# One layer of attention and mixture of experts: V is weighed three beats behind the scores instead of two

**Profile.** One profiled execution on the slowest core, in us unless ns is written; L12 is line 12 of the kernel. 1 busy time (PEld: TensorE's weight loads), 2 busy tenths in 40 slices (PEclk: granted clock), 3 DMA queues, 4 the chain that ended last, 5 costly groups with the idle time before them and its releaser, 6 DMA issues.

```text
span 735.1 us, 12199 instructions
## 1 busy us (share of the span) xinstructions
PE 701.0 (95%) x4349; PEld 439.6 (60%) x4349; DVE 419.5 (57%) x771; ACT 435.3 (59%) x594; POOL 169.8 (23%) x174
## 2 busy tenths in 40 slices
PE   4999979999999999999998999998999999999994
PEld 3777623333333333333387888887777777778883
DVE  2899873464646455464665634663333333445895
ACT  3554469999999999999945643111222222332256
POOL 0536021111000000000009521144232233206730
PEclk9999979999999999999999999999999999999998
DMA  8145958675767576575358116019945545425673
GB/s 314 62 150 167 193 162 233 113 112 99 129 99 128 92 121 95 101 110 95 93 124 323 58 58 214 1 42 366 343 165 172 163 161 165 144 87 154 194 226 128
DMA packets 56492, 109.46 MB, mean 149 GB/s; under 512 B 11568, under 2 KB 21424, under 8 KB 56432
## 3 DMA queue, kind: packets, MB, share of 16 engines
q1 hardware_dynamic: 40736, 70.89, 40.3%
q0 software_dynamic: 7216, 23.86, 11.0%
q10 hardware_dynamic: 8480, 13.91, 5.0%
HBM read 72.19 MB, written 31.98 MB: 142 GB/s over the span
## 4 chain that ended last, share of the span: by engine, by line
PE 74%; ACT 8%; DMA 6%; issue 5%; DVE 5%; SPq 1%; POOL 1%; ACTq 0%; POOLq 0%; DVEq 0%
PE out_ps L916 13%; PE bank L1755 11%; PE ring L899 11%; PE acc L466 10%; PE bank L1626 9%; ACT prob L784 6%; PE bank L1765 6%; PE bank L1671 4%; PE bank L1586 3%; PE bank L1736 3%; DMA q_st<-m_scratch 1%; PE bank L1609 1%; DVE rows L1525 1%; DMA d_c<-r_scratch 1%; DMA s_dn<-in_w_down 1%
## 5 line engine op out<-in xcount | busy, mean ns | idle before, releaser
L784 ACT ACTIVATE prob<-ring 128x1024 f32<-128x1024 f32 (+1 forms) x320 | 266.3, 1032 | 5.9 <-PE ring L899 5.9
L916 PE MATMUL out_ps<-prob,v_st 128*32 128x512 f32 (+3 forms) x1536 | 157.8, 498 | 0.3 <-DVE prob L875 0.3
L899 PEld LDWEIGHTS ring<-q_st,k_st 64*128 64x128 f32 x768 | 66.9, 187 | 133.7 <-ACT prob L784 89.3
L875 DVE TENSOR_TENSOR prob<-prob,cap 128x256 f32<-128x256 f32 (+1 forms) x192 | 96.3, 515 | 71.9 <-ACT prob L784 70.2
L899 PE MATMUL ring<-q_st,k_st 64*128 64x512 f32 (+3 forms) x768 | 131.6, 411 | 5.6 <-issue 3.5
L1755 PE MATMUL bank<-w_all,x_t 128*128 x376 | 91.6, 386 | 0.1
L1302 ACT ACTIVATE gate<-bank 128x128 f32<-128x128 f32 x47 | 13.0, 277 | 101.8 <-PE bank L1755 101.8
L1755 PEld LDWEIGHTS bank<-w_all,x_t 128*128 128x128 f32 x376 | 67.7, 190 | 9.3 <-issue 0.3
L1148 POOL DMA_INDIRECT x_g<-x_scratch,table x47 | 44.6, 949 | 97.0 <-PE bank L1736 95.6
L1503 DVE TENSOR_TENSOR acts<-bank,gate 128x128 f32<-128x128 f32 x47 | 13.7, 292 | 77.7 <-ACT gate L1302 77.7
L916 PEld LDWEIGHTS out_ps<-prob,v_st 128*32 128x32 f32 x1536 | 33.5, 108 | 39.1 <-issue 28.1
(11 more groups left out here) (231 smaller groups left out, 1120.5 us busy)
## 6 DMA issues: line engine op xcount, KB each, us to landing
y_scratch<-y ACTq DMA_DIRECT2D x47, 256.0 KB, 2.5
q_scratch<-parts SPq DMA_DIRECT2D x32, 256.0 KB, 3.6
q_st<-q_scratch SPq DMA_DIRECT2D x32, 256.0 KB
w_all<-in_w_gate_up SPq DMA_DIRECT2D x16, 512.0 KB, 8.5
k_st<-k_scratch SPq DMA_DIRECT2D x96, 64.0 KB
q_st<-q_scratch SPq DMA_DIRECT2D x32, 128.0 KB
rows<-in_x SPq DMA_DIRECT2D x4, 1024.0 KB, 9.7
o_c<-o_t SPq DMA_DIRECT2D x64, 64.0 KB, 3.9
```

The lines of the kernel that those rows point to most:

```text
L784: nc.scalar.activation(prob_view(kt, j, a, b), score_view(ring[n % 3], kt, half, j), ACT.Exp, scale=SCALE).then_inc(expd, 1)
L875: nc.vector.tensor_tensor(diag, diag, cap[:].unsqueeze(1).to_broadcast([P, heads, P]), ALU.min).then_inc(masked, 1)
L899: last = nc.tensor.matmul(view[:, 2 * z + jj if j is None else z, :], k_st[parity][rows, kt * P:(kt + 1) * P], q_st[parity][rows, jj, a:b] ...
L916: last = nc.tensor.matmul(out_ps[VW * h:VW * (h + 1), a:b], v_st[g % 2][:, kt, :], prob_of(kt)[:, h, a - first_of(kt):b - first_of(kt)], s ...
```

**Old kernel.**

| | before |
|---|---|
| median of 3 runs | 738.89 us (736.23 to 740.21) |
| the profiled execution's own time | 737.08 us |
| its span in the trace | 735.1 us |
| PE busy in the span | 701.0 us (95%) |
| ACT busy in the span | 435.3 us (59%) |
| DVE busy in the span | 419.5 us (57%) |
| `L784` exp, 320 instructions | 266.3 us, first start 98.5 us, last 365.3 us |
| `L916` weighing, 1536 matmuls | 157.8 us |
| `L899` scores, 768 matmuls | 131.6 us |

**Computes.**

```python
xq = apply_rotary_emb((x @ Wq).reshape(b, s, 32, 16))
xk = jnp.repeat(apply_rotary_emb((x @ Wk).reshape(b, s, 8, 16)), 4, axis=2)
xv = jnp.repeat((x @ Wv).reshape(b, s, 8, 16), 4, axis=2)
scores = jnp.einsum('bqhd,bkhd->bhqk', xq, xk) / math.sqrt(16)
scores = jnp.where(causal[None, None], scores, -jnp.inf)
probs = jax.nn.softmax(scores, axis=-1)
out = jnp.einsum('bhqk,bkhd->bqhd', probs, xv).reshape(b, s, 512)
return out @ Wo
```

**Patch.** TensorE's loop puts the weighing of a beat behind the scores of the beat three later, instead of two later. The list of beats, the buffers and all waits stay as they are.

```diff
@@ -659,7 +659,7 @@
     NB = len(BEATS)
     SEGS = [s for beat in BEATS for s in beat]
     UNITS, MASKS = 2 * NB, 12
-    AHEAD = 2
+    AHEAD = 3
 
     def span(kt, half):
         return max(half * CHUNK, kt * P), (half + 1) * CHUNK
```

**After the run.** The edit cost 5.8% of the run time.

| | before | after |
|---|---|---|
| median | 737.89 us (736.23 to 740.21) | 780.23 us (779.15 to 781.98) |
| ratio | | 1.0578, 95% interval 1.0558 to 1.0599 |
| span of the profiled execution | 735.1 us | 778.5 us |
| first and last start of an exp | 98.5 and 365.3 us | 97.7 and 407.1 us |
| PE, ACT busy in the span | 701.0, 435.3 us | 715.4, 442.5 us |

The change costs 42.3 us. It lies in the attention: from the first exp to the last it takes 309.4 instead of 266.8 us, 42.6 us more, and the last 325 us of the two traces have the same sums, 312.1 against 311.7 us of TensorE and 102.9 us of ScalarE in both.

A forecast was written before the change was run, and what follows sets the result against it. The prediction took ScalarE's exp as the attention's limit. Gaps of 1.1, 0.3 to 0.4 and 0.1 us, together about 1.5 us at each of 15 group boundaries, add 23 us, giving 761 us (753 to 767).

The forecast's parts named there:

- The direction and the place: Attention, 15 group boundaries: slower by over 0.5% (chance 0.92), by about 1.5 us of gaps before exps at each boundary.
- The tightest exp there: Inside a group: exps that reuse a buffer keep some slack, the smallest for key tile 7, about 0.15 us.
- ScalarE was the limit: Attention: ScalarE's exp, not TensorE, is the limit; busy throughout 180 to 220 us, so a change can only open gaps.
- The first gap: Group start, first exp: waits for beat 7's weighing, now behind the new group's first scores; a gap of 1.1 us.
- The second and third gap: Group start: beat 8's weighing comes some 0.3 to 0.4 us too late; beat 9 may cost 0.1 us.
- What was to come back: First group, where scores were late while ScalarE filled up: at most 1 us comes back.
- The rival: Attention: three score buffers absorb the gaps, only the first group's waits change; 738 us, chance 0.05 for the same time.

**Why the time rose, and why the prediction fell short of it.**

The attention works through 16 groups of 20 exps, in ten beats of two exps each. TensorE makes the scores for an exp, ScalarE the exp, and TensorE later weighs V with the result.

**The direction and the place were right.** The forecast was slower, at 761 us (753 to 767), where 780.23 us were measured; it was to come by gaps in front of exps at the 15 boundaries between groups, and none inside a group. The tightest exp there, the one for key tile 7, was given 0.15 us of slack, and indeed none inside a group waited for a buffer. The main cause of the 42.3 us is the reuse of the four probability buffers there: the first, third and fifth exp of a group overwrite buffers whose old contents are weighed in the previous group's last three beats, and with the distance of three these weighings stand on TensorE behind the scores of the new group's first three beats. ScalarE, which had no idle time at all between 140 and 340 us before, waits for them 45 times, 32.2 us in all. With only the last three beats of each group weighed a beat later, the kernel took 787.45 us. With only the first seven later it took 750.62 us and had none of these waits; its 12.7 us come from a place where TensorE weighs two beats in a row, which the changed kernel does not have. Beside them the kernel before took 737.88 us.

**ScalarE was the limit.** Before, the exps ran at 16.66 us for the 18,432 elements per partition of a group, 0.90 ns each, with no wait. The Trainium skill, ScalarE: Activation LUTs, Step-by-step: what each stage is for, gives 0.833 ns an element once the pipeline is full, whatever the function. By that figure a group would take an estimated 15.4 us; the trace lies 1.3 us above it, over 20 instructions. The chain of waits of the kernel before put 74% of the span on TensorE all the same, and between 120 and 340 us TensorE was busy for 218.8 of 220 us, with modelled ends. From neither can one tell that ScalarE sets the pace; that none of its exps waited there shows it.

**The first gap was sized well.** The forecast put the gap in front of a group's first exp at 1.1 us; measured are 1.08 us of idle. With only the weighing in front of that exp (beat 7) a beat later, this gap stood alone: the kernel took 756.5 us, 18.6 us more than before, and each group took 1.27 us more, of which 1.19 us were idle.

**The second and third gap were sized too small.** This is the step that failed, and the largest part of the shortfall. To the gaps in front of a group's third and fifth exp the forecast gave 0.3 to 0.4 us and 0.1 us; the trace has 0.49 us of idle in front of both. The loop that sets the second one runs from exp to scores to weighing to the exp after next: 2.42 us (from 215.62 to 218.04), where ScalarE needs about 1.8 us for the two exps. The forecast summed 0.4 us of scores and 0.85 us of weighing on the end of the shifted exp, without the hand-over (0.12 us from the modelled end of a weighing to the exp). The third gap, 0.1 us, it gave without any working. With only the weighings of beats 8 and 9 a beat later, these two gaps stood without the first and the kernel was 19.1 us slower, where the forecast gave them some 7 us.

**Restarts were left out.** Two exps in a row overlap in the profile; across a gap they don't. The 20 exps of a group are busy for 17.04 us with three gaps, where they took 16.66 before. That is 0.39 us for three gaps, 5.9 us over 15 boundaries. Gaps and restarts are 2.44 us a group, where 1.5 was forecast: 36.6 us against 23.

**The clock was left out.** Behind the first group TensorE's granted clock fell to 1.2 GHz in five of the groups, where it had been at 2.4 GHz from 140 to 380 us before. From 201.5 to 204.5 us it was 0.52. Just ahead of that TensorE had stood idle for 0.83, 0.56 and 0.56 us within 5 us, each time for an exp; before the change it had no such waits between 120 and 340 us. These five groups took 5.5 us more than five of the others, 0.3 us of it ahead of a fall of the clock, and 36.6 + 5.5 = 42.1 of the 42.3 us lost. The Trainium skill, TensorE: Matmul & The Clock Gate, What's actually happening, says that the gate follows how busy TensorE has been recently and knows a half-rate and a full-rate state; the trace agrees, as far as the kernel without these idle times kept the full clock, the one with them lost it at times, and only these two levels were seen. But the same idle times stand at boundaries where it did not fall, as the one at 216.69 us. With one or with two of the gaps in a group the granted clock stayed at 1.00 from 140 to 340 us; with all three it fell in five groups of the changed kernel, and in nine where only the last three beats are late. That the idle times let it fall is not shown by itself, and what decides in which groups it falls isn't settled by these runs.

**The sum of the shortfall.** Between 761 and 780.23 us lie 19.2 us. The gaps are 2.05 us a boundary in place of 1.5, which makes 8.3 us, 6 of them in the third gap; the restarts are 5.9 us and the groups with a fall of the clock 5.5 us. Together that is 19.7 us, with the forecast's roundings.

**What was to come back was small.** Up to 1 us was forecast to be won in the first group. Its two waits for scores fell from 4.66 and 1.24 us to 4.35 and 1.15 us, and the first of them stands ahead of the attention's first exp, so that inside the attention 0.09 us came back.

**The rival did not come.** The other outcome that the forecast named was 738 us, with the gaps hidden by the three buffers for scores. It could not hold: an exp that waits for its output buffer is held however many scores lie ready, and 45 exps were.

**What to carry to other kernels.**

Before a consumer is put further behind its producer, look for every buffer whose reuse waits for that consumer, and write out the order at the turn from one round to the next: there the distance is taken from the buffers, and the mean slack of the round does not help. Price a gap on the limiting engine with its hand-overs and its restart, and as a loop where one late start delays the next. If the gap also leaves TensorE idle, expect that its clock may fall and read the granted clock of the windows around.

**What the runs showed of the hardware.**

A restart of ScalarE after a wait costs about 0.1 to 0.2 us beside the idle time that the profile shows: the 20 exps of a group are busy for 16.66 us with no gap, for 16.73 and 16.84 us in two kernels with one gap, and for 17.04 us in the changed kernel with three. And TensorE's granted clock halved in the midst of a stage in which it was busy for 197.74 of 220 us and stood idle for about 0.8 us at a time at most: in five groups with every beat weighed later, in nine with only the last three later. Such a group took 0.7 to 2.3 us more. The same 24 matmuls took 1.72 us at the full clock and 3.16 us at the lower one.
